# Row transfers behind both powers of a step, warming products, and tile 14's scale in a fused attention and expert kernel

## The diff under test

The second layer norm's power no longer has a row transfer ahead of it within a step: all of a step's transfers stand at its end, and tiles 0 to 3 are sent one per step in steps 10 to 13, not two per step in steps 10 and 11. The number of warming products behind the projections is now 10 in steps 14 and 15, which had 4, and 14 in step 16, which had none. In the drain VectorE finds tile 14's gate sum, score and scale ahead of tile 15's largest logit, and reads tile 15's logits ahead of tile 14's ranks; TensorE finds tile 14's ranks ahead of ten warming products, not behind them.

```diff
--- before.py
+++ after.py
@@ -271,7 +271,7 @@
         expert_steps = Steps(NM, ahead=2, behind=1)
 
 
-        WARM_AT_FIRST, WARM_FOR_COPY, WARM_AT_END, WARM_FOR_PROJECTIONS, WARM_IN_DRAIN, WARM_BEFORE_EXPERTS = 18, 3, {-2: 4, -1: 4, 0: 8}, 4, 10, 80
+        WARM_AT_FIRST, WARM_FOR_COPY, WARM_AT_END, WARM_FOR_PROJECTIONS, WARM_IN_DRAIN, WARM_BEFORE_EXPERTS = 18, 3, {-2: 4, -1: 4, 0: 8}, {13: 0, 14: 10, 15: 10, 16: 14}, 10, 80
         LD_QKV, LD_GATE, LD_EXPERTS, CONSTS = 3 * 16, 3 * 16, NT * 16, 5
         FILLS = {step: (3 * step - 3, 3 * step) for step in range(1, FILL_PIECES // 3 + 1)}
         ps_H = [ps_T, ps_QKV]
@@ -279,7 +279,7 @@
 
         GROUPS = [Group(n, first, end) for n, (first, end) in
                   enumerate(((0, 4), (4, 8), (8, 10), (10, 11), (11, 12), (12, 14), (14, 15), (15, 16)))]
-        SCATTERS = {10: (0, 1), 11: (2, 3), 14: (4, 5), 15: (6, 7), 16: (8, 9)}
+        SCATTERS = {10: (0,), 11: (1,), 12: (2,), 13: (3,), 14: (4, 5), 15: (6, 7), 16: (8, 9)}
         group_of = [g for g in GROUPS for _ in range(g.size)]
 
         def completes(t):
@@ -450,7 +450,6 @@
                                              bounds_check=ROWS - 1, oob_is_err=False).then_inc(rows_stored, 16)
 
             def attention(step):
-                first, second = SCATTERS.get(step.base, (None, None))
                 t = step.tile(1)
                 if t:
                     if t.follows(2) and step.tile(2):
@@ -459,8 +458,6 @@
                 t = step.tile(-2)
                 if t:
                     add_bias(t)
-                if first is not None:
-                    scatter_rows(Tile(first))
                 t = step.tile(-3)
                 if t:
                     norm_power(t)
@@ -472,8 +469,8 @@
                     setup_gate()
                 if step.base == 0:
                     setup_rest()
-                if second is not None:
-                    scatter_rows(Tile(second))
+                for n in SCATTERS.get(step.base, ()):
+                    scatter_rows(Tile(n))
 
             attention_steps.run(attention)
             add_bias(Tile(15))
@@ -889,18 +886,18 @@
             normalise_rows(Tile(15))
             place(GROUPS[5])
             gate(GROUPS[6])
+            sum_gates(GROUPS[6])
+            find_scores(GROUPS[6])
+            find_scales(GROUPS[6])
             find_top(GROUPS[7])
+            read_logits(GROUPS[7])
             read_ranks(GROUPS[6])
-            read_logits(GROUPS[7])
             sum_slots(GROUPS[6])
             find_keys(GROUPS[7])
             add_seen(GROUPS[6])
             find_key_top(GROUPS[7])
             find_slots(GROUPS[6])
             find_onehot(GROUPS[7])
-            sum_gates(GROUPS[6])
-            find_scores(GROUPS[6])
-            find_scales(GROUPS[6])
             place(GROUPS[7])
 
             dve.wait_ge(count_done, 1)
@@ -1101,10 +1098,9 @@
                         setup()
                     if step.base == 1:
                         setup_rest()
-                elif step.tile(0):
-
+                elif step.tile(0) or step.tile(-1):
                     pe.wait_ge(v_read, 4 * NT)
-                    keep_warm(WARM_FOR_PROJECTIONS, ps_QKV)
+                    keep_warm(WARM_FOR_PROJECTIONS[step.base], ps_QKV)
                 if completes(step.tile(-6)):
                     find_ranks(completes(step.tile(-6)))
                 to, tx = step.tile(-2), step.tile(-4)
@@ -1177,8 +1173,8 @@
             keep_warm(WARM_IN_DRAIN)
             pe.wait_ge(ranks_read, 5)
             find_logits(Tile(15))
+            find_ranks(GROUPS[6])
             keep_warm(WARM_IN_DRAIN)
-            find_ranks(GROUPS[6])
             find_ranks(GROUPS[7])
             pe.wait_ge(half_down_ready, 1)
             nc.tensor.matmul(ps_O[0:1, 0:E], tile_share[:], seen[:], start=True, stop=False)
```

## What the kernel has to compute

```python
x = x + tanh(g_xattn[0]) * xattn(layernorm(x), ctx, ctx, mask, w_q, b_q, w_k, b_k, w_v, b_v, w_o, b_o)
x = x + tanh(g_ffn[0]) * ffn(layernorm(x), w_red, wg, w1, b1, w2, b2)

def ffn(x, ...):                        # E, D, F, GATE = 8, 128, 512, 16
    logits = (x @ w_red) @ (wg / max(norm(wg, axis=1), 1e-4)).T
    gates = softmax(logits)
    idx = argmax(gates); scores = gates[idx]
    h = gelu(x @ w1[idx] + b1[idx])     # exact gelu
    return (h @ w2[idx] + b2[idx]) * scores
```

## The kernel as it stood

| | |
|---|---|
| median of 3 runs | 170.47 us (170.28 to 172.88) |
| profiled execution, its own time | 170.4 us |
| its span | 168.7 us |
| PE busy | 151.3 us, 90% |
| DVE busy | 131.1 us, 78% |
| ACT busy | 98.4 us, 58% |
| POOL busy | 89.9 us, 53% |
| chain that ended last | PE 59%, DVE 21%, issue 9%, POOL 4%, DMA 2% |

### Its profile

One profiled execution on the slowest core, in us unless ns is written; L12 is line 12 of the kernel. 1 busy time (PEld: TensorE's weight loads), 2 busy tenths in 40 slices (PEclk: granted clock), 3 DMA queues, 4 the chain that ended last, 5 costly groups with the idle time before them and its releaser, 6 DMA issues.

```text
span 168.7 us, 5795 instructions
## 1 busy us (share of the span) xinstructions
PE 151.3 (90%) x1983; PEld 122.5 (73%) x1983; DVE 131.1 (78%) x463; ACT 98.4 (58%) x319; POOL 89.9 (53%) x155
## 2 busy tenths in 40 slices
PE   2899997999999999998998988796999999999960
PEld 2665774667766677665765867796899999999950
DVE  6849899999999999989999988684344776777610
ACT  3066766797766886768753530310677666666620
POOL 4575335555466438887565566440055444555551
PEclk9999999999999999999998696569999999999998
DMA  4360267465677531373001000114122222210000
GB/s 110 77 198 23 85 221 235 152 205 155 218 230 240 186 99 30 89 225 139 2 20 32 20 32 16 52 36 97 38 63 66 78 69 76 62 48 14 23 10 0
DMA packets 15422, 15.91 MB, mean 94 GB/s; under 512 B 2443, under 2 KB 12688, under 8 KB 15394
## 3 DMA queue, kind: packets, MB, share of 16 engines
q1 hardware_dynamic: 10914, 8.51, 18.9%
q10 hardware_dynamic: 3232, 4.90, 7.9%
q0 software_dynamic: 1248, 2.14, 4.0%
HBM read 8.71 MB, written 7.30 MB: 95 GB/s over the span
## 4 chain that ended last, share of the span: by engine, by line
PE 59%; DVE 21%; issue 9%; POOL 4%; DMA 2%; POOLq 1%; ACT 0%; DVEq 0%
PE ps_PT L1222 12%; PE ps_S L1082 8%; PE ps_T L1201 7%; PE ps_QKV L1201 6%; PE ps_PT L1092 6%; DVE under_max L835 4%; DVE row_max L829 3%; PE ps_O L1131 3%; DVE recip L804 2%; PE ps_S L1070 2%; PE ps_O L1138 2%; PE ps_PT L987 2%; PE ps_T L1036 2%; PE ps_S L1209 2%; PE ps_T L1024 2%
## 5 line engine op out<-in xcount | busy, mean ns | idle before, releaser
L490 POOL DMA_INDIRECT out_dram<-res,idx x23 | 22.8, 989 | 29.7 <-DVE idx L932 26.8
L529 ACT COPY probsT<-ps_PT 128x512 f32<-128x512 f32 x32 | 17.3, 588 | 17.2 <-PE ps_PT L1092 17.2
L409 POOL TENSOR_TENSOR k_st<-kT,own_head 128x512 f32<-128x512 f32 x16 | 16.7, 1044 | 18.9 <-DVE xn_sb L854 17.4
L1222 PE MATMUL ps_PT<-w_sb,hidT 128*128 (+1 forms) x184 | 24.5, 276 | 0.0
L1222 PEld LDWEIGHTS ps_PT<-w_sb,hidT 128*128 128x128 f32 x184 | 22.3, 192 | 0.3
L829 DVE TENSOR_REDUCE row_max<-ps_S 128x8 f32<-128x512 f32 x32 | 20.3, 675 | 1.3 <-PE ps_S L1082 1.3
L1082 PE MATMUL ps_S<-k_st,qT 32*64 32x256 f32 x256 | 21.1, 400 | 0.2
L448 POOL DMA_INDIRECT token_rows<-x_all,slot x16 | 16.4, 1026 | 8.1 <-DVE x_all L770 5.4
L549 ACT ACTIVATE probs<-under_max 128x512 f32<-128x512 f32 x32 | 19.0, 634 | 2.6 <-DVE under_max L835 2.4
L835 DVE TENSOR_TENSOR under_max<-ps_S,row_max 128x512 f32<-128x512 f32 x32 | 20.4, 680 | 0.0
L987 PE MATMUL ps_PT<-before_bf,ident_bf 128*128 128x128 bf16 x170 | 16.4, 270 | 3.1 <-POOL before_bf L390 3.1
(11 more groups left out here) (179 smaller groups left out, 341.2 us busy)
## 6 DMA issues: line engine op xcount, KB each, us to landing
token_rows<-zeros ACTq DMA_DIRECT2D x7, 655.5 KB, 5.0
w_sb<-in_w_b_dram SPq DMA_DIRECT2D x8, 258.0 KB
w_sb<-in_w_dram SPq DMA_DIRECT2D x8, 256.0 KB
tok<-token_rows SPq DMA_DIRECT2D x23, 66.5 KB, 1.9
cT<-in_ctx_T_dram SPq DMA_DIRECT2D x16, 64.0 KB, 2.3
x_all<-in_x_dram SPq DMA_DIRECT2D x1, 768.0 KB, 5.1
b_all<-in_b_dram SPq DMA_DIRECT2D x1, 512.0 KB, 4.0
out_dram<-res,idx POOLq DMA_INDIRECT x23, 2.3
```

Of the source, the lines that this page charges most:

```text
L490: nc.gpsimd.indirect_dma_start(out_rows, bass.IndirectOffsetOnAxis(ap=idx[:, j.n:j.n + 1], axis=0), res[j.of(4)][:], None, bounds_check=TO ...
L529: nc.scalar.copy(probsT[:, cols], ps_PT[:, cols]).then_inc(PT_read, 1)
L1222: ins = nc.tensor.matmul(ps_Y[j.of(2)], hidT[j.of(2)][:, c * P:c * P + P], w2_sb[:, bass.ds(e, 1), c, :].rearrange("p o d -> p (o d)"), st ...
```

## On the chip

Slower: a run takes 4.0% more time than it did.

| | before | after |
|---|---|---|
| median | 171.68 us (170.28 to 176.6) | 177.69 us (176.07 to 179.61) |
| ratio after / before | | 1.0397, 95% interval 1.026 to 1.0535 |
| profiled execution, its own time | 170.4 us | 177.99 us |
| its span | 168.7 us | 176.2 us |
| PE busy | 151.3 us, 90% | 158.6 us, 90% |

What follows compares the result with a forecast made beforehand. Attention steps were taken as paced by TensorE and VectorE together, the drain by one long chain from tile 14's norm power to first expert load. Terms written as -0.25 us, plus 0.35 us off for the clock, gave 169.9 us, range 167.8 to 171.5.

Steps and rivals of the forecast that it cites:

- A row transfer taken from ahead of a norm power: Early attention step: VectorE's 0.81 us wait for a power queued behind a row transfer goes, 0.45 us counted off.
- The added products: Six more products in each of two steps, 0.6 us in the half-clock one; first step and last step's 14, 0.15 us.
- Tile 14's later power: Last step: one more transfer, 1.28 us, stands ahead of tile 14's power on GpSimd; 0.8 us of it felt.
- The drain's new order: Drain: tile 14's scale comes early, tile 15's transfer at 111.3 us, not 111.78; 0.45 us off including the later power.
- More products may keep the clock up: Half-clock step or drain: TensorE kept at full speed saves one to two us; less likely than not, 0.35 us taken.
- Nothing was counted behind the last transfer: End of the drain: first expert load was named as the chain's end, but no term was given for landing and load.
- The base: Time before the change from which the forecast's savings were taken, with no term for the clock at the start.
- The way to the slow side: Clock stays low, added products cost their full 0.6 and 0.75 us, the drain's transfers bring nothing: 171.4 us.
- The four terms: Early wait removed -0.45, half-clock products +0.6, other products +0.15, last step and drain together -0.45; sum written as -0.25 us.

## Looking back

### Why the prediction was wrong

**The main cause of the measured 6.0 us is not in the moved work: in the profiled execution of the kernel after, TensorE ran at half clock until 26.1 us, and that put it 5.98 us behind at the first gate group, ahead of the first transfer that the change moves.** Eight equal matmuls took 1.97 us in it and 1.09 us before. The unchanged code of the kernel after, run again, showed the other start (1.09 us) and took 170.53 us, as the kernel before does with it (170.36). Over 47 executions of the kernel before and 10 of the one after the means are 173.4 and 176.1 us, so the measured 6.0 us hold a good part of such draws. For the profiled pair this is shown; for the medians it is inferred, as the start of each timed execution is not recorded.

**With the beginnings made alike the change cost 2.06 us**, measured with 116 more products at the start of both kernels (174.32 and 176.38 us). By estimate about half of it is a drain that gives nothing back, and about half is a 16 KB instruction fetch that the 26 added products moved onto the last row transfer or the first expert load. For the kernels without these start products the price is less sure: one pair of traces with both starts at full clock has spans of 168.6 and 168.8 us.

The steps of the prediction, one by one:

- *A row transfer taken from ahead of a norm power saves 0.45 us in an early step.* It measured 0.48, 0.52 and 0.50 us in three pairs of traces (the first, one of the same code run again, one with the 116 start products). The transfers moved by themselves gave 0.50 us, too. Right.
- *The added products cost 0.6 + 0.15 us.* From the first gate group that shows the saving to the normalising of tile 13 the kernel after lost 0.73, 0.88 and 0.62 us. The size came out, but by luck, as the cause failed: with the 116 start products and full clock, the products and the new drain alone lost 0.01 us over this stretch, and the moved transfers alone 0.61 us. 0.40 to 0.44 us are lost ahead of the first added product. There the trace after shows VectorE's slot work at 0.60 us instead of 0.35 and the scale work behind it at 0.38 instead of 0.21, beside a tensor product and a bias addition on GpSimd that the row transfer now ahead of them had put off. With the transfers alone these two took 0.61 and 0.37 us, with the products alone 0.35 and 0.22. That sharing the time with GpSimd is what slows them was not tried. What the products cost in a step at half clock was not measured by itself.
- *Tile 14's later power costs 0.8 us.* It measured 0.80, 0.81 and 0.81 us, and 0.82 with the transfers moved alone. Right.
- *The drain's new order gives back 1.25 us, for a net gain of 0.45.* This step failed: it held only against a drain at half clock, which the one profile in hand had. There tile 14's transfer waited 1.56 us for its scale, and 1.72 us came back. With the drain of the kernel before at full clock that wait was 0.34 and 0.35 us, its last four transfers already ran 1.26 to 1.33 us apart, and the new order lost another 0.03 and 0.05 us. The last transfer then starts 1.2 and 1.1 us later, not 0.45 us earlier. From the normalising of tile 13 to the last transfer the kernel before took 13.1 us in two executions with a drain at half clock and 11.4 us in three at full clock; the kernel after took 12.2 us either way. The term was sized from one draw of the clock.
- *More products may keep the clock up, worth 0.35 us on average.* Not borne out: the step that was at half clock before was so again after (0.50). Another execution of the same kernel before had full clock (1.00) in that step and in the whole drain, without any added product.
- *Nothing was counted behind the last transfer.* This is a step that failed. Landing and first load took 4.12 to 4.29 us in six traces in which the fetch lay ahead of the last transfer and 4.63 to 6.26 us in the five in which it lay 1.5 to 3.1 us behind its issue. Adding 26 products to the start of the kernel before, with nothing of the change, brought the delay (5.56 us, median 177.63 against 174.32, of which 1.25 are the products themselves). Taking 26 start products from the kernel after, which then had 90 more than at first, removed it (4.29 instead of 6.26 us). Its median fell from 176.38 to 174.12 us, of which a part is the shorter start.
- *The base was one number, 170.47 us, with a range of 167.8 to 171.5.* This is the step that failed by most: the clock at the start was put at nothing, and it was worth 5.98 us in the profiled pair. The kernel before itself runs from 169.57 to 178.35 us, and 22 of its 47 executions lie above 174 us. The way to the slow side that was priced, 171.4 us, held only the products and the drain.
- *The sum.* The four terms -0.45, 0.6, 0.15 and -0.45 add up to -0.15 us, not to the -0.25 written; a slip of 0.1 us that the outcome does not hang on.

The Trainium skill, "Runtime: NRT & Kernel Launch", section "Instruction fetch mechanics", says that an engine's instruction buffer is refilled in 16 KiB blocks of 256 instructions by a DMA queue of its own, and that crossing a block's end is mostly hidden. The trace agrees on the blocks: 16 transfers of 16,384 bytes, and a seventeenth with 232 instructions more. On the cost the measurement decides: here the fetch came in the way of another queue's data, and landing and load took 0.5 to 2.1 us longer.

What stays open: why TensorE starts at one clock or the other, whether the change alters the odds of either, and how often the drain is at half clock, on which it hangs whether the new order gains or loses. None of these was tried.

### What to carry to other kernels

Before a change is sized from one profile, run the kernel several times and look at matmul durations at its start and in its sparse stretches: a term read where the clock happened to be low may vanish in the next execution. Here 26 products, 52 instructions of TensorE, moved every later instruction fetch; with such a change, look where the fetch next to a lone transfer on the critical path falls, and move it with a few products elsewhere. Here two variants could be compared to a microsecond or two only when their starts were made alike. A total that comes out as predicted does not prove its terms: run each half of a change alone.

### What the hardware showed that was not expected

- TensorE can stay at half clock for a long time while its trace shows no idle time: from 14 to 26 us the trace after has it busy for 12.00 of 12.00 us (the ends of matmuls are modelled), while VectorE, which waits for its products, fell from 11.15 to 6.60 us. The printed clock was 1.00 in both. The matmul lengths (1.97 against 1.09 us) tell it, and the first clock record of the trace, the rise at 26.1 us. Windows before:

```profile
14.00:26.00 12.00, 11.29 (x182) 7.73 (x179) 11.15 (x36) 8.33 (x25) 4.82 (x14) 1.00 0.40 125
```

Windows after:

```profile
14.00:26.00 12.00, 12.00 (x63) 7.53 (x63) 6.60 (x15) 4.10 (x13) 2.84 (x10) 1.00 0.11 30
```

- The draw of the start is worth 62.00 - 56.32 = 5.68 us for one code. The Trainium skill, "TensorE: Matmul & The Clock Gate", Part 1, says that the warm-up differs from run to run and puts its penalty under 1% of a typical span. The trace agrees with the first; of the 168.8 us span here it was 3.4%, and the measurement decides.
- One 16 KB instruction transfer, 1.2 and 1.6 us long in two traces, can hold the last two packets of a row transfer back (they started 0.75 and 1.3 us behind the end of the other 30). TensorE was then idle for 3.77 and 4.04 us instead of 2.38, and its first eight expert products ran at half clock (2.08 and 2.07 instead of 1.16 us).
